# 97 of 4,816 gathered tiles fetched row by row by SP and ScalarE

**Profiler page.** How to read it: one execution, slowest core, us unless ns; L and a number is a source line. 1 busy time by engine, 2 the same in 40 slices (tenths; PEclk the granted TensorE clock), 3 DMA queues, 4 the chain that set the end, 5 groups by cost and what they waited for, 6 DMA issues and landing times.

```text
span 6131.4 us, 44814 instructions
## 1 busy us (share of the span) xinstructions
PE 2972.4 (48%) x11892; PEld 2284.8 (37%) x11892; DVE 2713.0 (44%) x5896; ACT 608.0 (10%) x1334; POOL 4548.2 (74%) x4831
## 2 busy tenths in 40 slices
PE   6245445555555545555555555554444444444444
PEld 5234334443433333333333333333333333333333
DVE  6999999666666623333333333332121221211212
ACT  3112122222122100000000000000000000000000
POOL 6777777777777567777777777776777777777776
PEclk9677777766666656666666666665555555555555
DMA  6233223333232222222222222222222222222222
GB/s 178 54 88 96 83 83 91 88 88 87 84 87 87 80 65 80 80 77 80 80 77 80 80 77 80 80 77 60 59 60 60 59 60 60 59 60 60 59 59 56
DMA packets 265745, 468.95 MB, mean 76 GB/s; under 512 B 102461, under 2 KB 155365, under 8 KB 265477
## 3 DMA queue, kind: packets, MB, share of 16 engines
q0 software_dynamic: 154112, 315.93, 20.0%
q1 hardware_dynamic: 108132, 148.59, 6.9%
q10 hardware_dynamic: 3232, 1.44, 0.1%
HBM read 343.56 MB, written 122.05 MB: 76 GB/s over the span
## 4 chain that ended last, share of the span: by engine, by line
POOL 49%; issue 16%; PE 1%; DVE 0%; DMA 0%; POOLq 0%; ACT 0%; SPq 0%; ACTq 0%; DVEq 0%
POOL rows L686 49%; PE bank L1010 0%; DVE picked L1049 0%; POOLq L601 0%; DMA rows<-rel_table,rel_index 0%; DMA rel_table<-tab 0%; DMA rows<-msg_table,msg_index 0%; DVE tab L1070 0%; PE bank L1024 0%; PE bank L774 0%; PE bank L996 0%; DMA kind_of<-kind_line 0%; ACT tab L953 0%; DVE y L1097 0%; DVE normed L1082 0%
## 5 line engine op out<-in xcount | busy, mean ns | idle before, releaser
L686 POOL DMA_INDIRECT rows<-rel_table,rel_index x3152 | 2973.7, 943 | 1040.1 <-issue 960.1
L774 PE MATMUL bank<-onehot,rows 128*128 128x128 f32 x9632 | 2120.7, 393 | 2919.6 <-ACTq L660 2081.0
L774 PEld LDWEIGHTS bank<-onehot,rows 128*128 128x128 f32 x9632 | 1857.6, 288 | 3295.0 <-ACTq L660 2321.4
L686 POOL DMA_INDIRECT rows<-msg_table,msg_index x1600 | 1511.1, 944 | 501.4 <-issue 481.0
L765 DVE TENSOR_TENSOR agg<-agg,bank 128x128 f32 x602 | 170.8, 284 | 2149.5 <-PE bank L774 2146.7
L734 DVE TENSOR_TENSOR onehot<-bank,place 128x1024 f32<-128x1024 f32 x602 | 731.8, 1216 | 16.5 <-ACT agg L939 3.8
L1010 PE MATMUL bank<-wr,feat 128*128 128x512 f32 x784 | 612.4, 927 | 18.0 <-ACT feat L969 15.4
L751 DVE SCALAR_TENSOR_TENSOR rows<-rows,weight,bank 128x128 f32<-128x128 f32 x1600 | 438.7, 341 | 339.8 <-DMA rows<-msg_table,msg_index 339.8
L1049 DVE TENSOR_TENSOR picked<-bank,chosen 128x512 f32<-128x512 f32 x392 | 263.2, 689 | 713.7 <-ACT tab L953 706.4
L657 ACT ACTIVATE rows<-rows 128x512 f32<-128x512 f32 x416 | 261.1, 630 | 1321.7 <-DVE rows L751 1321.6
L1060 DVE TENSOR_REDUCE place<-picked 128x128 f32<-128x1024 f32 x196 | 372.2, 1899 | 10.5 <-DVE picked L1049 0.5
(11 more groups left out here) (123 smaller groups left out, 1185.9 us busy)
## 6 DMA issues: line engine op xcount, KB each, us to landing
rel_table<-tab SPq DMA_DIRECT2D x196, 512.0 KB, 2.8
rows<-rel_table,rel_index POOLq DMA_INDIRECT x3152, 2.5
rows<-msg_table,msg_index POOLq DMA_INDIRECT x1600, 2.5
x_dram<-normed SPq DMA_DIRECT2D x98, 64.0 KB
xin<-x_dram SPq DMA_DIRECT2D x98, 64.0 KB, 2.1
xin<-in_x_dram SPq DMA_DIRECT2D x97, 64.0 KB, 2.1
out_dram<-normed SPq DMA_DIRECT2D x97, 64.0 KB, 2.1
tab<-in_x_dram SPq DMA_DIRECT2D x24, 256.0 KB, 4.2
```

Source lines behind the costliest of these rows:

```text
L686: nc.gpsimd.indirect_dma_start(rows[:, u, t, :], None, table, bass.IndirectOffsetOnAxis(ap=table_index[:, g, t:t + 1], axis=0)).then_inc(s ...
L774: ins = nc.tensor.matmul(ps_edge[k][:, 0:P], rows[:, st.u, t, :], onehot[:, k, t, :], start=t == 0, stop=t == TPG - 1)
```

**Old kernel.**

- time, median of 3 runs: 6133.09 us
- the profiled execution's own time: 6133.16 us
- its span in the trace: 6131.4 us
- TensorE matmul busy: 2972.4 us (48%)
- VectorE busy: 2713.0 us (44%)
- ScalarE busy: 608.0 us (10%)
- POOL busy: 4548.2 us (74%)
- chain that ended last: POOL / issue: 49% / 16% of the span
- software DMA queue (POOL's gathers): 154112 packets, 315.93 MB
- first hardware DMA queue (SP): 108132 packets, 148.59 MB

**Reference program.**

```python
def _L0_gnn_ref(node_feats, edge_feats, src, dst, W_msg, b_msg, W_out, b_out):
    edge_in = node_feats[src] * edge_feats[:, None]
    msg = jax.nn.relu(edge_in @ W_msg + b_msg)
    agg = jax.ops.segment_sum(msg, dst, num_segments=node_feats.shape[0])
    return jax.nn.relu(agg @ W_out + b_out)
...
def _rgcn_layer(x, W, SW, b, src, dst, rel):
    xt = jnp.einsum('nd,rde->rne', x, W)      # 8 relations
    msg = xt[rel, src]
    agg = jax.ops.segment_sum(msg, dst, num_segments=x.shape[0])
    return jax.nn.relu(agg + x @ SW + b)
...
x = _layernorm(x + _L0_gnn_ref(x, edge_weight, src, dst, ...))
x = _layernorm(x + _L1_gnn_ref(x, ...))       # _rgcn_layer twice
```

**Modification.** For 97 groups (17 in layer 0, 40 in each of layers 1 and 2) POOL issues seven indirect DMAs in place of eight. The eighth tile is fetched by SP (17, 23 and 23 tiles) or by ScalarE (0, 17 and 17) into one of two buffers that each of the two engines has for this. The row numbers lie along one partition (`ids`); the engine loads eight of them into registers at a time and issues one DMA of one row of 512 bytes for each, 128 to a tile. SP does 24 rows a step in layer 0 from step 9 on, and 32 a step in layers 1 and 2 from step 1 on; ScalarE 24 a step in layers 1 and 2, between its other work. A tile's last row is issued two steps before the step that consumes it. VectorE writes the row numbers, one extra copy per chunk in layer 0 and two small operations per half later; in layer 0 ScalarE applies the Relu to the fetched tile in an instruction of its own. The first eight groups' gathers now signal the same semaphores as the others.

```diff
+FETCHES = 2
+EIGHT = 8
...
         own_row = place[:, GROUPS:, :].rearrange("p g t -> p (g t)")
+        spare_int = rel_index[:, GROUPS:, :].rearrange("p g t -> p (g t)")
+        ids = [spare_int[:, 0:2 * P].rearrange("p (c n) -> p c n", c=2),
+               spare_int[:, 2 * P:4 * P].rearrange("p (c n) -> p c n", c=2)]
+        spare_float = weight[:, GROUPS:, :].rearrange("p g t -> p (g t)")
+        extra = {"SP": spare_float[:, 2 * P:4 * P].rearrange("p (k d) -> p k d", k=2),
+                 "ACT": spare_int[:, 4 * P:6 * P].bitcast(F32).rearrange("p (k d) -> p k d", k=2)}
...
                 nc.vector.tensor_copy(f_src, e_src).then_inc(sems.flt, 1)
+                if not sorted_edges:
+                    nc.vector.tensor_copy(ids[0][0:ROWS, c, :], e_src[:, GROUP - P:GROUP])
...
-        def gathered(st):
-
-            return (st.n - st.u + RING * (1 - st.early)) * (16 * HALF // RING)
+        def gathered(st, h):
+
+            full = (st.n - st.u + RING * (1 + st.late)) * (16 * HALF // RING)
+            if st.late or h == 0:
+                return full
+            return full - 16 * sum(n <= st.n and n % RING == st.u
+                                   for a in (by_sync, by_act) for n in a.uses)
...
+            other, m = fetched_by(layer, st)
             nc.scalar.wait_ge(sems.hot, st.n + 1)
             for h in range(2):
                 if layer == 0:
                     nc.scalar.wait_ge(sems.scaled, st.n * 2 + (h + 1))
-                    v = rows[:, st.u, h * HALF:(h + 1) * HALF, :]
+                    own = h and other is not None
+                    if own:
+                        nc.scalar.activation(other.tile(m), other.tile(m), ACT.Relu)
+                    v = rows[:, st.u, h * HALF:(h + 1) * HALF - own, :]
                     nc.scalar.activation(v, v, ACT.Relu).then_inc(sems.ready, 1)
                 else:
-                    nc.scalar.wait_ge(sems.rows[st.u][h], gathered(st))
+                    nc.scalar.wait_ge(sems.rows[st.u][h], gathered(st, h))
+                    if h and other is not None:
+                        other.wait(nc.scalar, m)
                     nc.scalar.sem_inc(sems.ready, 1)
...
+            other, _ = fetched_by(layer, Block(g, FIRST[layer], n, RING))
+            for t in range(TPG - (other is not None)):
                 nc.gpsimd.indirect_dma_start(
                     rows[:, u, t, :], None, table,
                     bass.IndirectOffsetOnAxis(ap=table_index[:, g, t:t + 1], axis=0)
-                ).then_inc(s_early[u] if n < EARLY else edge_main.rows[u][t // HALF], 16)
+                ).then_inc(edge_main.rows[u][t // HALF], 16)
...
+        class Fetch:
+
+
+            def __init__(self, name, starts, rates, q):
+                self.name = name
+                self.starts = starts
+                self.rates = rates
+                self.groups = []
+                self.base = []
+                for layer, (start, rate) in enumerate(zip(starts, rates)):
+                    self.base.append(sum(len(a) for a in self.groups))
+                    found = []
+                    while rate:
+                        end = start - (-(len(found) + 1) * P // rate) - 1
+                        g = PAIR * (end + 2) + q
+                        if g >= COUNT[layer] - 1:
+                            break
+                        found.append(g)
+                    self.groups.append(found)
+                self.uses = [FIRST[layer] + g for layer in range(3) for g in self.groups[layer]]
+
+            def number(self, layer, g):
+
+                return self.base[layer] + self.groups[layer].index(g)
+
+            def tile(self, m):
+                return extra[self.name][:, m % FETCHES, :]
+
+            def wait(self, eng, m):
+
+                eng.wait_ge(s_fetched[self.name][m % FETCHES], 16 * P * (m // FETCHES + 1))
+
+            def eight(self, eng, layer, step, k):
+
+
+                rate = self.rates[layer]
+                e = (step - self.starts[layer]) * (rate // EIGHT) + k
+                i, part = divmod(e, P // EIGHT)
+                if not (0 <= e and k < rate // EIGHT and i < len(self.groups[layer])):
+                    return
+                m, g = self.base[layer] + i, self.groups[layer][i]
+                c, p = divmod(g, SIDE if layer else ROWS)
+                if e == 0:
+                    tables_ready(eng, layer)
+                if part == 0:
+                    if m >= FETCHES:
+                        eng.wait_ge(edge_main.prod, self.uses[m - FETCHES] + 1)
+                    if layer:
+                        eng.wait_ge(s_stage, STAGES * c + PACKED)
+                    else:
+                        eng.wait_ge(lay.flag, 1)
+                table = rel_tables[layer - 1] if layer else msg_table
+                _, at = nc.values_load_multi_w_load_instructions(
+                    ids[1 if layer else 0][p:p + 1, c, part * EIGHT:(part + 1) * EIGHT],
+                    engines=[eng.engine], min_val=0, max_val=(NP * R if layer else N) - 1,
+                    skip_runtime_bounds_check_because="the DMA checks its address")
+                for j in range(EIGHT):
+                    row = part * EIGHT + j
+                    eng.dma_start(self.tile(m)[row:row + 1, :], table[bass.ds(at[j], 1), :]
+                                  ).then_inc(s_fetched[self.name][m % FETCHES], 16)
+
+        by_sync = Fetch("SP", (9, 1, 1), (24, 32, 32), 0)
+        by_act = Fetch("ACT", (0, 1, 1), (0, 24, 24), 1)
+
+        def fetched_by(layer, st):
+
+            if not st.late:
+                for a in (by_sync, by_act):
+                    if st.b in a.groups[layer]:
+                        return a, a.number(layer, st.b)
+            return None, 0
...
+                        nc.vector.wait_ge(sems.rows[st.u][h], gathered(st, h))
                     for j in range(HALF):
                         t = h * HALF + j
                         product = ps_tab[h][:, j * D:(j + 1) * D]
+                        tile = rows[:, st.u, t, :]
+                        if other is not None and t == TPG - 1:
+                            other.wait(nc.vector, m)
+                            tile = other.tile(m)
                         ins = nc.vector.scalar_tensor_tensor(
-                            out=rows[:, st.u, t, :],
-                            in0=product if convert else rows[:, st.u, t, :],
+                            out=tile, in0=product if convert else tile,
                             scalar=w[:, 0, t:t + 1],
                             in1=bm[:, :] if convert else ps_bm, op0=ALU.mult, op1=ALU.add)
...
         def pe_group(layer, sems, st):
             k = st.u % 2
+            other, m = fetched_by(layer, st)
             for h in range(2):
                 nc.tensor.wait_ge(sems.ready, st.n * 2 + (h + 1))
                 for j in range(HALF):
                     t = h * HALF + j
-                    ins = nc.tensor.matmul(ps_edge[k][:, 0:P], rows[:, st.u, t, :],
+                    tile = rows[:, st.u, t, :]
+                    if other is not None and t == TPG - 1:
+                        tile = other.tile(m)
+                    ins = nc.tensor.matmul(ps_edge[k][:, 0:P], tile,
                                            onehot[:, k, t, :], start=t == 0, stop=t == TPG - 1)
...
+                        linked(v.tensor_scalar(held_int[0:r, 0:P], word[:, GROUP - P:GROUP],
+                                               P.bit_length() - 1, None,
+                                               ALU.logical_shift_right))
+                        linked(v.tensor_scalar(ids[1][0:r, c, :], held_int[0:r, 0:P], -1.0, 0.0,
+                                               ALU.add, ALU.max))
...
+                by_sync.eight(eng, 0, step, g % PAIR)
...
+            by_sync.eight(eng, 0, step, 2)
...
                     act_ready(layer, edge_main, st)
+                    for k in range(q, by_act.rates[layer] // EIGHT, PAIR):
+                        by_act.eight(eng, layer, step, k)
...
                 if layer == 0 and eng is nc.sync:
                     sync_trim(eng, s)
+                elif eng is nc.sync:
+                    for k in range(by_sync.rates[layer] // EIGHT):
+                        by_sync.eight(eng, layer, s, k)
```

More of the change, by code:

```diff
@@ L41, with __init__ @@
 class Block:
-    def __init__(self, b, first, u, ring=UNROLL, early=0):
+    def __init__(self, b, first, u, ring=UNROLL, late=0):
         self.b = b
@@ L49, in __init__ @@
         self.u = u % ring
-        self.early = early
+        self.late = late
 class At:
@@ L71, in group @@
             return None
-        return Block(g, first, self.u * per_step + q, RING)
+        return Block(g, first, self.u * per_step + q, RING, 1)
 def pipeline(eng, emit, steps, full):
@@ L312, in build @@
         edge_main = EdgeSems("e")
-        s_early = ring_sems("s_early", RING)
+        s_fetched = {"SP": ring_sems("s_fetched_sp", FETCHES),
```

(21 more changed lines are left out.)

**Estimate beforehand.** The prediction took POOL's indirect DMAs to bound all three layers: 6133 us less 121 us for 97 removed gathers gives 6012 us, plus 3 us for collisions and later tails makes 6015 us, range 5998 to 6070 us.

**Effect.** New time over old: 0.9845, so faster.

The changed kernel takes 6038.54 us, the median of four runs (6038.11 to 6039.07); the kernel before took 6133.76 us in the runs beside it. The ratio is 0.9845, 95% interval 0.9828 to 0.9862: 95.2 us less, where a plain count of the removed gathers gives 121 us. The profiled execution took 6038.8 us, with a span of 6037.0 us.

A forecast was written before the change was run, and what follows sets the result against it.

The forecast's parts named there:

- The main cause of the gain: Layers 1 and 2, POOL: 80 gathers removed at 1.248 us each, a gather of 943 or 944 ns plus its issue gap.
- The step that failed: All three layers: POOL bounds the kernel, issuing one indirect DMA after another and waiting for almost nothing else.
- the term of 17 gathers x 1.245 = 21.2 us: Layer 0, POOL: 17 gathers removed from its path at 1.245 us each, part of the 121 us removed in all.
- the 3 us for collisions: Whole kernel: 3 us added to the forecast time for collisions and later tails.
- SP's cost: SP, 32 rows a step: stores 11.4 us, four address loads 6.6 us, 18.0 us in all, under POOL's 19.5 us.
- The forecast slow case: SP: each address costs its own load, 31.2 us a step against 19.5, ending near 8165 us; slower given 0.14.
- The waits for the next table: POOL between layers: 80.0 us waiting for the next layer's table, its only other time, kept whole.
- ScalarE's fetches: ScalarE, 24 rows, 8.5 us a step: its delay of a group by some microseconds is hidden by the ring.

**Why the prediction was right in its direction and 23.5 us too low.**

The forecast was 6015 us in a range of 5998 to 6070 us, faster with a chance of 0.81; measured were 6038.5 us, against 6133.8 us before. The direction and the range held, the size did not: 95.2 us came where 121 us had been counted, 3 us of which the forecast gave back.

**The main cause of the gain** is that POOL issues fewer indirect DMAs in layers 1 and 2, where it is the only limit. The forecast priced each at its 0.944 us and the gap behind it, 1.248 us. From the first to the last gather of these two layers the trace goes from 3955.7 to 3856.3 us: 99.4 us for 80 tiles, 1.243 us each. With the fetches of layer 0 taken out and these 80 left, the kernel gained 96.7 us (6048.13 beside 6144.88 us), as much as with all 97. This step was right.

**The step that failed** is the first sentence of the forecast, that POOL bounds the kernel in all three layers, and with it the term of 17 gathers x 1.245 = 21.2 us. It is true of POOL's path as it was, not as SP's new work made it. The forecast held SP's time against POOL's step of 19.5 us, and only for the 32 rows a step of layers 1 and 2; for layer 0 it made no sum, and no sum stood behind the 3 us for collisions. In layer 0 POOL's step is the wrong measure: between its two stretches of trim work (preparing the edges of layer 1) VectorE, with 13 to 17 us a step, catches up with POOL, and SP must keep up with it because VectorE needs SP's small `kind_of` transfer in every step. SP's step is 17.4 us there, and `kind_of` stands behind two batches of eight rows in it. VectorE waited 22.7 us for it between 475 and 593 us, entered its second stretch of trim work 29 us late, and from 783 to 1040 us POOL found its ring of buffers full twelve times, for 20.8 us beyond its usual gaps. That is the 21.2 us saved there, returned: layer 0 took 1997.9 us from its first to its last gather out of `msg_table`, 1997.5 before. The profile of the kernel before had shown the risk, with VectorE busy at 9 tenths in six neighbouring slices of layer 0 (153 to 1073 us); the forecast did not use that row:

```profile
DVE  6999999666666623333333333332121221211212
```

Four runs show this cause. With only 16 rows a step in layer 0, and the small transfers issued ahead of them, VectorE's wait was gone, POOL's waits on TensorE between 600 and 1100 us fell from 24.6 to 0.3 us, and the kernel took 6023.6 us, 110.4 us less than before with 91 fetched tiles. Either half alone gave 102.7 us (16 rows) and 103.2 us (order); the times of these runs lie within one another's intervals, and the traces part them. Of what its fetched tiles should have saved, layer 0 lost 21.6 us in the changed kernel, 15.0 with the order alone, 4.2 with 16 rows alone and 1.1 with both. With the 17 tiles of layer 0 alone the kernel took 6138.8 us against 6134.1: they earned nothing.

**SP's cost** was near in sum and wrong in its parts. The forecast had 356 ns a row and 1647 ns for eight addresses. A row's instructions take 294 ns, but rows follow each other every 0.42 us, and the load of eight numbers takes 793 ns, with a register operation of 37 ns for each row in place of the 147 ns. The profile's 3.16 us for eight issues and the load before them are about 4.1 us a batch, where the forecast's 18.0 us a step of four were 4.5 us a batch. In layers 1 and 2 this is below the step of POOL, as forecast, and SP still waits 294 us for ScalarE's table in 2165 to 4100 us. The Trainium skill, "DMA: Bandwidth & Descriptors", section "Latency and other measured facts", gives a floor of about 600 ns for a tensor load. The load of one number took 438 ns at the least and 471 in the median here, below that floor, and the measurement decides; the load of eight numbers, 683 ns at the least, stays above it.

**The forecast slow case**, one load for each address and a kernel near 8165 us, did not come: 1008 loads served 8064 rows.

**The waits for the next table**, kept whole at 80.0 us, were 80.5 us. They were called the only other time on POOL's path, though in layer 0 POOL also waited 20.5 us for TensorE; 14.1 us of that was one wait at the start, and the rest stood in place of ordinary gaps. **ScalarE's fetches**, forecast to be hidden, were: the 99.4 us of layers 1 and 2 include its 34 tiles. **The start and the ends** cost 4.6 us together, where the forecast had 3 us for collisions and later tails: 2.2 us before the first gather out of `msg_table`, 1.3 us between layers 0 and 1 and 1.1 us after the last gather. With 21.6 us in layer 0 (20.8 of them in the twelve waits) and 0.4 us in layers 1 and 2 that is 26.6 us, the whole gap between the 121.0 us counted and the 94.4 us by which the span shrank.

**What to carry to other kernels.**

When work moves to an idle engine, hold its time against the shortest step of whatever waits for that engine, not against the average step of the bottleneck. A stretch in which another engine catches up is where a ring gets its slack; time lost there shows up later, elsewhere and under another name, here some 200 us later as POOL waiting for TensorE. And look at the order in the queue: a small transfer that another engine needs now belongs ahead of a batch that is needed two steps later.

**What the runs showed of the hardware.**

Each row fetched by SP or ScalarE costs two packets, whatever the sixteen by which it raises its semaphore. The DMA queues after (packets, MB, share of 16 engines):

```profile
q1 hardware_dynamic: 124260, 152.75, 7.4%
q10 hardware_dynamic: 11936, 3.69, 0.3%
...
```

SP's queue had 108132 packets before: 16128 more for 8064 rows. ScalarE's had 3232: 8704 more for 4352 rows. The Trainium skill, "DMA: Bandwidth & Descriptors", section "Why a DMA increments its semaphore by 16 and not by 1", says that a DMA issued on a hardware queue uses up to sixteen engines, that only those it uses raise the semaphore by one each, and that the issuing sequencer writes the rest at once. The trace agrees with one engine for a row: the packets added to SP's queue are 8064 of 512 bytes and 8064 of 4 bytes, one with the data and one more for each row.

POOL's gather lasted 944 or 945 ns in the mean beside 12,416 new small DMAs, against 943 and 944 before: the other queues' traffic slowed it by 1 ns at most.

At the very start, ScalarE's two issues of the weights `wr`, which the change does not touch, took 10.59 us in place of 3.05. ScalarE's first activation then came at 16.8 us instead of 9.2, and POOL's first gather at 18.71 instead of 11.03. Only 2.2 us of it reached the first gather out of `msg_table`, since POOL waits there for TensorE anyway (8.7 us, 14.1 before). In the six other changed kernels the two issues took 4.53 to 9.55 us and POOL's first gather came at 12.81 to 17.98 us, so this cost varies from one execution to the next; why it is longer than before was not tried.
